# An edge attention kernel: softmax weights in a PSUM bank of their own, key and query attributes in one matmul, sums in three banks

### Which function is being tuned?

```
h = layernorm(x)                                  # 3125 nodes x 256
qkv = h @ Wqkv + bqkv                             # q, k: 16 heads x 8; v: 16 heads x 16
for each of 50000 edges e = (s, t):               # edges sorted by s
    qe = q[s] * SCALE + (edge_attr[e] @ Wq_rpe + bq_rpe)
    ke = k[t]         + (edge_attr[e] @ Wk_rpe + bk_rpe)
    compat[e] = sum over d of qe * ke             # one number per head
attn = segment_softmax(compat, s)
x = x + segment_sum(v[t] * attn, s)
h = layernorm(x)
w = h @ wr + br                                   # router; the best 1561 nodes are kept
y = (gelu(h @ w1 + b1) @ w2 + b2) * w             # for the kept nodes, 0 for the others
x = x + h + y
```

### What does the change do?

The queries and keys of a batch share one tensor of two banks, `P_qk`, laid out tile by tile as 128 query and 128 key columns. One bf16 matmul of 256 columns a tile writes both attribute parts; the gathered keys are added by two matmuls of 256 columns in place of one of 512; ScalarE's copy of the keys now comes before the node part of the queries. The transposed softmax weights go to a bank of their own, `P_weights`, in the order of the tiles; VectorE multiplies values by them from PSUM, and ScalarE still copies them to SBUF for the denominators. The sums of a batch's two tile pairs rotate through three banks. The steps' order changes on all engines: weighting, summing and adding come one step later, the one-hot matrix is built one step earlier, and carries, weight transposes and rescaling move to a later step.

```diff
-        P_rows, P_q, P_k, P_max = ps("ps_rows"), ps("ps_q"), ps("ps_k"), ps("ps_max")
+        P_rows, P_max, P_weights = ps("ps_rows"), ps("ps_max"), ps("ps_weights")
+        P_qk = ctx.enter_context(nc.psum_tensor("ps_qk", [128, 1024], F32))
+
+        def side(which, tiles=slice(0, BATCH)):
+            return P_qk[:].rearrange("p (t s d) -> p t s d", t=BATCH, s=2)[:, tiles, which]
...
-        P_z = [ps(f"ps_z{k}") for k in range(BATCH)]
+        P_z = [ps(f"ps_z{k}") for k in range(3)]
...
-        ADD_LAG, SUM_LAG, WEIGH_LAG = 7, 6, 5
+        ADD_LAG, SUM_LAG, WEIGH_LAG = 8, 7, 6
...
+        def bank(q, b, k):
+
+            return P_z[(2 * (q * NBATCH + b) + k) % 3][0:BN, 0:ACCW]
...
-                B, g, rg, pg, bb = batch(n, cyc, p, b, 2)
+                B, g, rg, pg, bb = batch(n, cyc, p, b, 1)
                 if exists(B):
-                    act.wait_ge(attr_transposed, B + 1)
+                    act.wait_ge(node_transposed, B + 1)
+
                     act.wait_ge(q_ready, B + 1)
-                    nc.scalar.activation(attr_rows[:, bb % 2], P_parts[:], ACT.Copy).then_inc(attr_rows_ready, 1)
-                B, g, rg, pg, bb = batch(n, cyc, p, b, 1)
+                    if bb == 0:
...
+                        nc.scalar.activation(first_node[:, pg:pg + 1], P_nodes[:, 0:1], ACT.Copy)
+                    nc.scalar.activation(node_rows[:, bb % 2], P_nodes[:], ACT.Copy).then_inc(node_rows_ready, 1)
+                A, ga, ra, pa, ba = batch(n, cyc, p, b, 2)
+                if exists(A):
+                    act.wait_ge(records_in[pa], ra * 16 + 16)
+
+                    act.wait_ge(sums_ready, A * BATCH + BATCH)
+                    for t in range(BATCH):
+                        last = nc.scalar.activation(distance[:, t], iota[:, 0:BN], ACT.Abs, scale=-1.0, bias=rec[:, pa, ba * BATCH + t, LOW:LOW + 1])
+                    last.then_inc(distance_ready, 1)
+                if b == 2 and exists(m, NSC):
+                    act.wait_ge(weights_transposed, m + 2)
+
+                    act.wait_ge(den_ready, m * NBATCH + 1)
+                    nc.scalar.activation(weights[:].rearrange("p t h -> p (t h)"), P_weights[:, 0:W], ACT.Copy).then_inc(weights_ready, 1)
+                if exists(A):
+                    act.wait_ge(attr_transposed, A + 1)
+                    if not isinstance(A, int) or A > 1:
+                        act.wait_ge(q_ready, A)
+                    nc.scalar.activation(attr_rows[:, ba % 2], P_parts[:], ACT.Copy).then_inc(attr_rows_ready, 1)
...
                         act.wait_ge(product_ready, B)
-                    nc.scalar.activation(keys[:, bb % 2], P_k[:], ACT.Copy).then_inc(keys_ready, 1)
-                    act.wait_ge(node_transposed, B + 1)
-
-                    act.wait_ge(q_ready, B + 1)
-                    if bb == 0:
...
-                    nc.scalar.activation(node_rows[:, bb % 2], P_nodes[:], ACT.Copy).then_inc(node_rows_ready, 1)
...
-                    act.wait_ge(shifted_ready, m + 2)
-                    act.wait_ge(weights_transposed, m + 1)
-                    act.wait_ge(rescaled, m + 2)
-                    nc.scalar.activation(weight_rows[:], shifted[:], ACT.Exp, scale=-1.0).then_inc(exp_ready, 1)
-                    act.wait_ge(weights_transposed, m + 2)
...
-                    nc.scalar.activation(weights[:].rearrange("p (k i) h -> p k i h", i=PT),
-                                         P_max[:, 0:W].rearrange("p (i k h) -> p k i h", i=PT, k=PARTS), ACT.Copy).then_inc(weights_ready, 1)
+                    nc.scalar.activation(keys[:, bb % 2].rearrange("p (t d) -> p t d", d=QK), side(1), ACT.Copy).then_inc(keys_ready, 1)
+                if exists(A):
+                    act.wait_ge(distance_ready, A + 1)
+                    nc.scalar.activation(onehot[:, pa, ba * BATCH:(ba + 1) * BATCH], distance[:], ACT.Relu, scale=-1.0, bias=ones[:, 0:1]).then_inc(onehot_ready, 1)
...
+                if b == 1 and exists(m, NSC):
+                    act.wait_ge(shifted_ready, m + 2)
+                    act.wait_ge(weights_transposed, m + 1)
+                    act.wait_ge(rescaled, m + 2)
+                    nc.scalar.activation(weight_rows[:], shifted[:], ACT.Exp, scale=-1.0).then_inc(exp_ready, 1)
...
-                        nc.vector.tensor_tensor(a, a, P_z[2 * (bz % 2) + k][0:BN, 0:ACCW], ALU.add).then_inc(added, 2)
+                        nc.vector.tensor_tensor(a, a, bank(pz, bz, k), ALU.add).then_inc(added, 2)
+
+                def weigh():
+                    if exists(V):
+                        tiles = slice(bv * BATCH, (bv + 1) * BATCH)
+                        dve.wait_ge(weights_ready, gv + 1)
+                        dve.wait_ge(sums_ready, V * BATCH + (RING * SC - BATCH))
+                        nc.vector.tensor_tensor(weighted[:, bv % 2, :, :, 0:HEAD_V],
+                                                kv[:, pv, tiles, QK:KV].rearrange("p t (h d) -> p t h d", d=HEAD_V),
+                                                P_weights[:, bv * BATCH * HEADS:(bv + 1) * BATCH * HEADS].rearrange("p (t h) -> p t h", h=HEADS).unsqueeze(3).broadcast_to([128, BATCH, HEADS, HEAD_V]),
+                                                ALU.mult).then_inc(weighted_ready, 1)
...
                 if b == 1 and maxima:
-                    full_maxima(m)
+                    carries(m)
                 if exists(B):
                     dve.wait_ge(keys_ready, B + 2)
...
-                    nc.vector.tensor_tensor(product[:], keys[:, bb % 2], P_q[:], ALU.mult).then_inc(product_ready, 1)
+                    nc.vector.tensor_tensor(product[:].rearrange("p (t d) -> p t d", d=QK), keys[:, bb % 2].rearrange("p (t d) -> p t d", d=QK),
+                                            side(0), ALU.mult).then_inc(product_ready, 1)
+                if b != 2:
+                    weigh()
                 if b == 0 and maxima:
                     scan_forward(m)
+                if b == 1 and maxima:
+                    full_maxima(m)
+                if b == 2 and maxima:
+                    factors(m)
                 if exists(B):
                     dve.wait_ge(product_ready, B + 2)
@@ -1021,20 +1049,11 @@
...
                 add_sums(1)
-                if b == 1 and maxima:
-                    factors(m)
-                if exists(V):
-                    tiles = slice(bv * BATCH, (bv + 1) * BATCH)
-                    dve.wait_ge(weights_ready, gv + 1)
-                    dve.wait_ge(sums_ready, V * BATCH + (RING * SC - BATCH))
-                    nc.vector.tensor_tensor(weighted[:, bv % 2, :, :, 0:HEAD_V],
-                                            kv[:, pv, tiles, QK:KV].rearrange("p t (h d) -> p t h d", d=HEAD_V),
-                                            weights[:, tiles, :].unsqueeze(3).broadcast_to([128, BATCH, HEADS, HEAD_V]), ALU.mult).then_inc(weighted_ready, 1)
-                if b == 0 and maxima:
-                    carries(m)
+                if b == 2:
+                    weigh()
                 if isinstance(n, int) and n == 0 and b == 2:
                     chain_structure()
-                if b == 2 and maxima:
+                if b == 3 and maxima:
                     rescale_carried(m, (p - 1) % RING)
...
-                            pe.wait_ge(added, Z * BATCH + (2 * k + 2))
+                            pe.wait_ge(added, Z * BATCH + (2 * k + 4))
                             for t in range(2):
-                                last = nc.tensor.matmul(P_z[2 * (bz % 2) + k][0:BN, 0:ACCW], onehot[:, pz, bz * BATCH + 2 * k + t],
+                                last = nc.tensor.matmul(bank(pz, bz, k), onehot[:, pz, bz * BATCH + 2 * k + t],
                                                         weighted[:, bz % 2, 2 * k + t].rearrange("p h d -> p (h d)"), start=t == 0, stop=t == 1)
...
+                if b == 3 and exists(m, NSC):
                     pe.wait_ge(max_step, m * MAX_STEPS + MAX_STEPS)
-                    pe.wait_ge(weights_ready, m + 1)
                     nc.tensor.matmul(P_max[0:BN, 0:HEADS], ones[0:HEADS, 0:BN], factor[:], start=True, stop=True).then_inc(factor_spread, 1)
+                if b == 1 and exists(m, NSC):
+                    pe.wait_ge(max_step, m * MAX_STEPS + 3)
+                    pe.wait_ge(rows_ready, m + 1)
+                    nc.tensor.matmul(P_max[0:HEADS, 0:2 * PARTS], head_of[:], end_values[:].rearrange("p j k -> p (j k)"), start=True, stop=True).then_inc(ends_gathered, 1)
                 B, g, rg, pg, bb = batch(n, cyc, p, b, 1)
...
+                if exists(B):
+                    pe.wait_ge(onehot_ready, B + 1)
+                    pe.wait_ge(attr_rows_ready, B + 2)
+                    for k in range(BATCH):
+                        last = nc.tensor.transpose(P_nodes[:, k * 128:(k + 1) * 128], onehot[:, pg, bb * BATCH + k].bitcast(BF16)[:, 1::2], ident_b[:])
+                    last.then_inc(node_transposed, 1)
...
+                sums(range(0, 1))
```

(115 more changed lines are left out.)

### Where does the old version spend its time?

The page is one execution under the profiler, slowest core; times in us unless marked ns, Lnnn a source line. Parts: engine busy times, 40 slices in busy tenths (PEclk is TensorE's granted clock), DMA queues, the critical chain, the costliest instruction groups (busy, mean ns, idle before and its releaser), DMA issues. The chain is left out here.

```text
span 1497.9 us, 32151 instructions
## 1 busy us (share of the span) xinstructions
PE 1238.6 (83%) x8383; PEld 952.0 (64%) x8384; DVE 1059.2 (71%) x2954; ACT 681.9 (46%) x1738; POOL 878.9 (59%) x864
## 2 busy tenths in 40 slices
PE   5387877787787777189999999999999987489998
PEld 4276656666666555057777777777776765367776
DVE  8466665666566655257887888787788777788993
ACT  0032222222222222177777777777777773233332
POOL 0057777777777777576777777777777761000000
PEclk9985555555655565589999999999999999699999
DMA  9701101110111011365556656656656694401002
GB/s 380 202 20 34 34 28 33 34 34 29 34 34 34 28 34 34 99 168 155 161 163 169 162 159 173 169 154 171 169 154 168 169 127 50 149 1 44 0 0 86
DMA packets 118987, 151.55 MB, mean 101 GB/s; under 512 B 73942, under 2 KB 94502, under 8 KB 118694
## 3 DMA queue, kind: packets, MB, share of 16 engines
q0 software_dynamic: 41216, 100.18, 24.8%
q1 hardware_dynamic: 73998, 46.86, 11.2%
q10 hardware_dynamic: 3736, 4.06, 0.8%
HBM read 117.05 MB, written 33.93 MB: 101 GB/s over the span
## 5 line engine op out<-in xcount | busy, mean ns | idle before, releaser
L788 POOL DMA_INDIRECT kv<-kv_rows,rec x448 | 477.7, 1066 | 151.4 <-issue 140.7
L400 POOL DMA_INDIRECT edge_records<-record,slot x392 | 396.3, 1011 | 137.7 <-issue 131.6
L1064 PE MATMUL ps_z<-weighted,onehot 128*128 128x272 f32 x896 | 239.1, 405 | 0.6 <-DVE weighted L1030 0.6
L1064 PEld LDWEIGHTS ps_z<-weighted,onehot 128*128 128x128 f32 x896 | 160.7, 192 | 32.2 <-issue 4.0
L570 PEld LDWEIGHTS ps_a<-running,low_rows 128*128 128x128 f32 x784 | 146.6, 283 | 34.1 <-issue 33.8
L570 PE MATMUL ps_a<-running,low_rows 128*128 128x25 f32 x784 | 144.5, 343 | 9.7 <-issue 9.6
L823 ACT ACTIVATE distance<-iota_row,rec 128x128 f32<-128x128 f32 x448 | 142.1, 396 | 0.0
L1030 DVE TENSOR_TENSOR weighted<-kv,weights 128x1024 f32<-128x1024 f32 x112 | 136.2, 1216 | 2.3 <-ACT weights L864 2.3
L1142 PE MATMUL ps_q<-q_sb,node_rows 128*128 x1344 | 134.6, 222 | 0.0
L560 PE MATMUL ps_a<-ident_bf,low_b 128*128 128x128 bf16 x392 | 94.5, 289 | 47.1 <-DVE same_before L497 47.1
L1010 DVE TENSOR_TENSOR product<-keys,ps_q 128x512 f32<-128x512 f32 x112 | 76.5, 683 | 67.9 <-PE ps_q L1142 66.5
(11 more groups left out here) (222 smaller groups left out, 2310.6 us busy)
## 6 DMA issues: line engine op xcount, KB each, us to landing
edge_records<-empty SPq DMA_DIRECT2D x16, 840.0 KB, 22.4
rec<-edge_records SPq DMA_DIRECT2D x28, 480.0 KB, 5.5
kv<-kv_rows,rec POOLq DMA_INDIRECT x448, 3.2
edge_records<-record,slot POOLq DMA_INDIRECT x392, 2.2
kv_rows<-kv_out SPq DMA_DIRECT2D x25, 192.0 KB
x_sb<-in_x_dram ACTq DMA_DIRECT2D x1, 3072.0 KB
attr_sb<-in_edge_attr_dram SPq DMA_DIRECT2D x1, 2646.0 KB
x_again<-in_x_dram SPq DMA_DIRECT2D x4, 640.0 KB, 4.9
```

The source lines that it names most:

```text
L400: nc.gpsimd.indirect_dma_start(out=records, out_offset=bass.IndirectOffsetOnAxis(ap=slot[:, u, k:k + 1], axis=0), in_=record[:, u, k, :], ...
L788: nc.gpsimd.indirect_dma_start(out=kv[:, u, t, :], out_offset=None, in_=kv_rows, in_offset=bass.IndirectOffsetOnAxis(ap=rec[:, u, t, DST:D ...
L1064: last = nc.tensor.matmul(P_z[2 * (bz % 2) + k][0:BN, 0:ACCW], onehot[:, pz, bz * BATCH + 2 * k + t], weighted[:, bz % 2, 2 * k + t].rearr ...
```

### What were the times without the change?

| what | value |
|---|---|
| time, median of 3 runs | 1497.31 us |
| profiled execution: its time / its span | 1499.65 / 1497.9 us |
| busy in the span: TensorE, VectorE, ScalarE, GpSimd | 83%, 71%, 46%, 59% |
| attention stage, about | 621 us (first gather) to 1280 us |
| busy between 700 and 800 us: TensorE, VectorE, ScalarE, GpSimd | 96.9, 79.9, 75.0, 78.1 us |
| granted TensorE clock there (share of full) | 1.00 |

### What did the forecast say?

TensorE was taken to pace the edge loop at 22.2 us a chunk. Most of 1.75 us of waits removed, less 0.9 us of new ones, nets 25 us; an extra lag step returns 3 to 4: 1476 us, range 1457 to 1494.

### Did it help?

Run time went up by 4.8%.

The changed kernel took 1568.63 us (median of 4 runs, 1566.52 to 1570.22) against 1497.36 us: 1.0478 times the time before, 95% interval 1.0459 to 1.0496. The forecast was 1476 us.

A forecast was written before the change was run, and what follows sets the result against it.

The forecast's parts named there:

- the allowance of 0.9 us a chunk for all new waits: Edge loop: third-bank reuse, VectorE's fuller second step and queries following the keys' copy take back 0.9 us a chunk.
- the fused attribute matmul for nothing: TensorE, attribute parts: the fused matmul streams the same columns as the two it replaces, so it was given nothing.
- The forecast of what the new order and the third bank would give: Edge loop: later weight transposes and carries remove most of 1.75 us; after new waits, net 0.9 us a chunk, 25 us.
- 1.75 us a chunk: First two steps of a chunk: some 0.45 and 1.3 us taken as waits, most to be removed by the later order.
- The one that it named, for the exponential: TensorE ahead of the weight transposes: 0.67 us of the waits were for the exponential.
- the new one that it foresaw: Third sum bank, reused after three pairs: a step's first sums want VectorE's last addition of the step before; within 0.9 us.
- GpSimd's gathers: Edge loop, 20 us a chunk: stretching beside the weighting should shrink, so they should not hold the loop above 20.5 us.
- The strongest adverse case of the prediction: Shared bank pair chains its work; with additions costs 2.2 us a chunk, not 0.9: 1513 us; chance of slower 0.12.
- 4.8 us for the last step: Last of a chunk's four steps in the kernel before: 4.8 us, by what is left of the chunk.

### Why was the prediction wrong?

The main cause of the slowdown: the change makes TensorE wait, right ahead of the 12 query matmuls whose addresses it has to compute, so it can no longer compute them ahead of time. These matmuls add the node part of the queries, in each of the 112 steps of the edge loop (28 chunks of four steps). They start 0.13 us apart instead of 0.055 us. In one chunk the four blocks that they form took 6.38 us, against 3.82 us in a kernel with queries and keys in a bank each and all else as changed; 28 times this difference is 72 us. That kernel took 1473.99 us against 1568.63; with only a wait added at that point to the kernel before, it took 1565.62 us against 1497.66; the changed kernel with the addresses fixed, and the wait kept, took 1487.43 us. The sequencer's address instructions show it directly: the first comes 0.9 us ahead of its matmul in a step with few waits of the kernel before, and 0.1 us ahead in the changed kernel.

- The step that failed is the allowance of 0.9 us a chunk for all new waits, in which the queries that now follow the copy of the keys were included. Sharing the banks alone cost 3.0 us a chunk (24.2 against 21.2). The allowance compared finish times alone: the copy ends about when the sums in between end, so the wait looked nearly free. As a wait it was: from the sums to the queries it took 0.13 us more in the step compared. Its price was in the supply of instructions behind it. The bank pair as a whole costs 94.6 us: with fixed addresses behind the same wait some 82 us of them went, and 11 us are a later first chunk.
- Taking the fused attribute matmul for nothing was right for its columns (0.44 us for four of 256, against 0.23 us for four of 128, with the other four gone from the query block). The key matmuls in two pieces took 0.86 us against 0.91.
- The forecast of what the new order and the third bank would give was right in size, and this was in part luck: with them and without the pair the kernel gained 23.7 us against 1497.66 (forecast: about 21, with the pair). The prediction had put 1.75 us a chunk down to waits that would mostly go. The one that it named, for the exponential (0.72 us below), did go, but the new one that it foresaw, sums held up by VectorE's last addition, is seen at 0.84 us in one step of a chunk. Of the 0.73 us by which a chunk shrank (21.95 to 21.22 us), 0.65 lay in shorter query blocks (4.47 to 3.82 us), a term that the prediction did not have. In the profiled executions 5.3 us more came from earlier first score transposes (651.0 against 656.3 us).
- GpSimd's gathers did shrink beside a weighting that reads its weights from PSUM, 1076 to 968 ns, and did not hold the loop. Nor had they before: one in the middle of the stage started at 890.41 us and landed 3.1 us later, and TensorE read its batch at 898.92 us, 5.4 us after that. By the Trainium skill, GPSIMD Engine Reference, section "Specifications", VectorE instructions with two SBUF inputs contend with GpSimd for the SBUF interface. The two traces agree.
- The strongest adverse case of the prediction named the right part, the chain of product, attributes, keys and queries through the shared pair, but priced it as waiting on data, at 1513 us; it came to 1569 us, for the same missing term.
- The trace before held a warning. In steps 0 and 1 of a chunk, the first two of four, TensorE waited shortly ahead of the query block (for the part ends, and for the exponential), and there the block took 1.28 and 1.37 us (886.01 to 887.29 and 892.38 to 893.75 us) instead of the 0.91 us of steps 2 and 3. Two groups of three query matmuls in step 0, and the wait in step 1:

```profile
886.31 0.33 PE L1142 MATMUL ps_q<-q_sb,node_rows 128*128 x3
...
886.54 0.47 PE L1142 MATMUL ps_q<-q_sb,node_rows 128*128 x3
...
891.17 0.44 PE L1122 MATMUL ps_max<-ident,weight_rows 128*128 128x128 f32 x2 [0.72 <-ACT weight_rows L859]
```

The address instructions began only 0.36 to 0.46 us ahead there, and the block fell from 0.055 to 0.13 us a matmul halfway. The prediction put steps 0 and 1 down to waits alone, though 0.83 us of its 1.75 us lay in these blocks, and never compared the same block between steps. It also took 4.8 us for the last step from an average chunk; this one took 4.50 us (898.48 to 902.98).

The Trainium skill, Advanced Engine Details and Errata, section "Sequencer Loop", has engine instructions pushed into a queue while control instructions run in the sequencer itself, with later engine instructions queued meanwhile. The runs agree with it: where the address instructions ran 0.9 us ahead, the matmuls started 0.055 us apart, and where they ran 0.1 us ahead, 0.13. The Trainium skill, TensorE: Matmul & The Clock Gate, section "Wait — 56ns, not 53.3ns?", gives 55.6 ns from start to start for 128 columns at 2.4 GHz; at granted clock 1.00 the traces agree, with 55 ns.

### What carries over to other kernels?

A wait costs more than the time until its semaphore comes: it stops the preparation of everything behind it. Where matmuls have addresses computed at run time, keep ready work between the last wait that holds the engine and the first of them, here about 1.4 us for 12 matmuls (an estimate: 0.5 us until the first address instruction and 0.9 us of head start; 1.0 us was too little), or give them addresses that need no computing. When two results are to share a bank, ask which new wait the sharing forces and what stands behind it; and read start-to-start distances within a block, in several steps, since a starved TensorE still reads as 98% busy.

### What did the runs show of the hardware?

A matmul with its address computed at run time costs 0.13 us to supply when nothing is ready, against 0.055 us to run at 128 columns and granted clock 1.00. The deficit is not made up within a block of 12. What counts is how far ahead of its matmul the first address instruction comes: 0.84 to 0.89 us ahead (kernel before, steps 2 and 3 of a chunk) all 12 matmuls started at the full rate, 0.36 to 0.5 us ahead (its steps 0 and 1, and the changed kernel with the wait moved ahead of the sums) about half of them, 0.1 us ahead (the changed kernel) none. The estimate 12 x (0.13 - 0.055) = 0.9 us fits this. TensorE's busy share rose with the starvation (96.9 us of 100 before, 98.4 us after, between 700 and 800 us), because the modelled ends of 0.22 us cover gaps of 0.13 us.

The first chunk starts later wherever the shared pair is in place: its score transposes come at 662.1 us in the changed kernel and 664.5 us with fixed addresses, against 651.0 us with a bank each, 656.3 in the kernel before and 652.3 in that kernel with the wait added. Between 640 and 660 us the granted clock was 0.65 and 0.50 in the first two and 0.97 to 1.00 in the last three (0.50 is 1.2 GHz, 1.00 is 2.4). As fixed addresses do not help there, it is not the supply of instructions; no run tells whether the waits of the pair or the lower clock came first. From 700 us on the granted clock is 1.00 in all of them.
